# Two deformable convolutions on one core: the second and third stage in one block on one arena, near columns in PSUM

## The chip, the cores and the metric

The kernel runs on one core of a Trainium2 chip. The metric is device time in microseconds (us) for one launch. The kernel before takes 3503.86 us, the median of 3 runs (3488.39 to 3527.88).

Engines are named as in the profile: PE is TensorE's matmul, PEld its weight load, DVE is VectorE, ACT is ScalarE, POOL is GpSimd, SP is SyncE, which only issues transfers here. "Granted clock" (PEclk) is the share of TensorE's full clock of 2.4 GHz that the chip granted; 0.50 is its lower level of 1.2 GHz.

## What is computed

x has 8 images of 512 channels and 52 x 52 pixels in fp32. Two modulated deformable convolutions follow each other, each with batch norm and a leaky relu of slope 0.1, and x is added at the end:

```python
def _dcnv2(x, w_off, b_off, w, b, k, pad):
    om = conv(x, w_off) + b_off                 # offsets and mask: 3 * k * k channels
    oy, ox, mask = om[:, :P], om[:, P:2 * P], sigmoid(om[:, 2 * P:])
    val = _bilinear(x, oy + base_y, ox + base_x) * mask[:, None]
    return jnp.einsum('ncphw,ocp->nohw', val, w) + b
h = _bn_lrelu(_dcnv2(x, w_off1, b_off1, w1, b1, 1, 0), ...)   # 512 -> 256 channels, 1 x 1
h = _bn_lrelu(_dcnv2(h, w_off2, b_off2, w2, b2, 3, 1), ...)   # 256 -> 512 channels, 3 x 3, 9 taps
return x + h
```

The bilinear sample of a pixel and a tap is a weighted sum of four neighbours, each a row of all channels.

## The kernel before

The 21632 pixels of all images are 169 tiles of 128. There are three stages, and a barrier of all engines stands between each two of them.

Stage 1 (to about 312 us) multiplies x by the 1 x 1 weights, which may go ahead of the sampling, and writes the product to a table in HBM; a row of the table holds the 256 values of a pixel and those of the pixel below. Products in fp32 are made of three products of a high and a low part, here and in stage 3.

Stage 2 (L492 to L855) works tile by tile. POOL issues an indirect gather (L603) that brings, for 128 pixels, 1024 values each (512 KB): two table rows, "near" and "far", each of two lines. There are 8 slots for these (SLOTS). ACT scales the near columns into PSUM (L669), DVE adds the far ones (L771, one input in the slot and one in PSUM), and two more operations of DVE (L784, L792) add the two lines. Out of the result come the second table (table2, written in 13 chunks from ACT's queue) and, by a small convolution on TensorE, the plan of stage 3: table rows and four weights for each pixel and tap, computed in chunks by DVE (L817 to L835) and ACT (L714 to L721) and written to HBM by SP (L592).

Stage 3 (L858 to L1154) works on 43 "supers": 41 of 4 tiles (512 pixels), one of 3 and one of 2. Each has 9 taps. A unit is one tile of one tap; there are 1521. For each unit:

- POOL issues the gather (L1011) into one of 18 slots (GATHERS); it waits for `sampled` of the unit 18 before.
- ACT `scale_near` (L1024) scales the near columns in their slot, 128 x 512.
- DVE `add_far` (L1070) adds the scaled far columns to them, in the slot.
- ACT `scale_line` (L1031), two units behind, scales the first line into `val`; DVE `add_line` (L1077), three units behind, adds the second one, and counts `sampled`.

For each tap, that is after four units: TensorE transposes `val` (8 matmuls, L1129) into one of two buffers of `psum_val`; ACT `upper` (L1037) rounds that into `val_hi`; DVE `lower` (L1084) writes the rest into `val_lo`; TensorE `multiply` (24 matmuls of 128 x 512, L1142) adds to `psum_acc`. TensorE's order is transposes of tap r, then multiply of tap r-2. For each super: `evacuate` (L1046, ACT) four times, `relu` (L1091) and `residual` (L1101) on DVE four times each, during steps 4 and 5 of the next super (EVACUATE, RELU, RESIDUAL); SP stores the result, loads 1 MB of x for the residual (L970) and the plan of a super (L962).

Every engine's order in stage 3 is written out by hand (`position`, each engine's `step`): a round of 18 taps, one turn of it unrolled, then a loop over 19, then the rest unrolled. In ACT's and DVE's step r, `upper` and `lower` belong to tap r-3. PSUM holds 4 banks of psum_acc and 2 x 2 of psum_val.

## Time and profile before

| | |
|---|---|
| median of 3 runs | 3503.86 us |
| the profiled execution, as timed | 3499.36 us |
| its span in the trace | 3497.6 us |
| its mean granted clock | 0.941 |
| stage 1, stage 2, stage 3 | to about 312, to about 692, to the end |
| PE / DVE / ACT / POOL busy | 90% / 79% / 71% / 65% |
| gathers (POOL's queue) | 891 MB of 1127 MB moved |

The page gives busy time by engine and the costliest groups of instructions; the trace answers questions on a stretch of time, an engine or a line. Times in rows are us from the span's start. "Idle before, releaser" says how long the engine had stood before a group and what ended most of it; "issue" means that it waited for nothing that the profile shows. A busy share over the whole span mixes three stages with different limits.

### The profile page before, as it was taken

The numbers are of one execution on the slowest core, as the hardware profiler recorded it, in microseconds if no ns is written. First come the engines' busy times: TensorE is split into PE (matmuls) and PEld (weight loads), VectorE is DVE, ScalarE is ACT, GpSimd is POOL, SyncE is SP. The second block draws the span as 40 slices with busy tenths as digits, with TensorE's granted clock in tenths as the row PEclk, the third lists the DMA queues.
The fourth block names the chain that finished last, engine by engine and source line by source line (L and its number), as shares of the span: only waits on it lengthen the run. The fifth ranks groups of instructions, "written<-read, shape, count | busy, mean of one in ns | idle before, by whom it ended". The sixth has DMA issues, their size and how long they took to land.

```text
span 3497.6 us, 53440 instructions
## 1 busy us (share of the span) xinstructions
PE 3137.9 (90%) x15660; PEld 2521.7 (72%) x15660; DVE 2777.2 (79%) x4851; ACT 2490.6 (71%) x4737; POOL 2274.0 (65%) x1701
## 2 busy tenths in 40 slices
PE   6996888769889899999899899989989989989998
PEld 6995444357778778777677777777778768778878
DVE  6546999677779789888788787888779778788976
ACT  4565777567668678777677787777768668678865
POOL 0002444277777778887787787877777786787873
PEclk9998999979999999999899999999999899999999
DMA  9998999788998999989898998988998898998985
GB/s 309 327 337 289 396 393 375 286 333 297 328 333 290 326 343 323 340 322 335 308 323 295 333 336 295 356 294 308 341 341 303 322 341 292 329 338 302 350 318 177
DMA packets 455983, 1126.69 MB, mean 322 GB/s; under 512 B 42716, under 2 KB 201564, under 8 KB 455696
## 3 DMA queue, kind: packets, MB, share of 16 engines
q0 software_dynamic: 244672, 891.09, 70.5%
q1 hardware_dynamic: 122960, 145.46, 12.2%
q10 hardware_dynamic: 88192, 88.61, 7.4%
q14 instruction: 131, 1.07, 0.1%
q8 instruction: 28, 0.46, 0.1%
HBM read 987.98 MB, written 137.04 MB: 322 GB/s over the span
## 4 chain that ended last, share of the span: by engine, by line
PE 66%; issue 8%; DVE 3%; DMA 1%; another core or an unknown queue 1%; ACT 1%; POOL 0%; DVEq 0%; ACTq 0%; POOLq 0%
PE psum_acc L1142 56%; PE psum_val L1129 9%; DMA gather<-table,plan_in 1%; DVE gather L1070 1%; DVE val L1077 1%; ACT gather L1024 1%; DVE val_lo L1084 0%; DVE z_sb L1091 0%; ACT val L1031 0%; POOL gather L1011 0%; DVE stage L1101 0%; ACT z_sb L1046 0%; ACT val_hi L1037 0%; DMA plan_in<-plan 0%
## 5 line engine op out<-in xcount | busy, mean ns | idle before, releaser
L1011 POOL DMA_INDIRECT gather<-table,plan_in x1521 | 2108.3, 1386 | 687.2 <-issue 427.5
L1070 DVE SCALAR_TENSOR_TENSOR gather<-gather,plan_in 128x512 f32<-128x512 f32 x1521 | 1131.3, 744 | 524.9 <-ACT gather L1024 391.4
L1142 PE MATMUL psum_acc<-val_hi,w_hi 128*128 128x512 f32 (+2 forms) x3096 | 1259.8, 407 | 57.5 <-issue 50.1
L1142 PE MATMUL psum_acc<-val_lo,w_hi 128*128 128x512 f32 (+2 forms) x3096 | 1225.9, 396 | 45.9 <-issue 44.5
L1142 PE MATMUL psum_acc<-val_hi,w_lo 128*128 128x512 f32 (+2 forms) x3096 | 1227.7, 397 | 43.7 <-issue 42.4
L1024 ACT ACTIVATE gather<-gather,plan_in 128x512 f32<-128x512 f32 x1521 | 1088.3, 716 | 209.2 <-DMA gather<-table,plan_in 152.6
L1031 ACT ACTIVATE val<-gather,plan_in 128x256 f32<-128x256 f32 x1521 | 760.5, 500 | 146.3 <-DVE gather L1070 135.2
L1142 PEld LDWEIGHTS psum_acc<-val_hi,w_hi 128*128 128x128 f32 x3096 | 598.9, 193 | 190.9 <-issue 77.0
L1142 PEld LDWEIGHTS psum_acc<-val_hi,w_lo 128*128 128x128 f32 x3096 | 597.4, 193 | 186.1 <-issue 67.1
L1077 DVE SCALAR_TENSOR_TENSOR val<-gather,plan_in,val 128x256 f32<-128x256 f32 x1521 | 724.7, 476 | 0.0
L1142 PEld LDWEIGHTS psum_acc<-val_lo,w_hi 128*128 128x128 f32 x3096 | 599.2, 194 | 164.1 <-issue 58.4
L1037 ACT ACTIVATE val_hi<-psum_val 128x1024 fp32r<-128x1024 f32 (+2 forms) x387 | 386.3, 998 | 271.5 <-remote 239.7
L1129 PE MATMUL psum_val<-ident,val 128*128 128x128 f32 x3042 | 422.6, 279 | 99.0 <-issue 93.0
L1129 PEld LDWEIGHTS psum_val<-ident,val 128*128 128x128 f32 x3042 | 363.8, 143 | 171.9 <-issue 126.8
L1084 DVE TENSOR_TENSOR val_lo<-psum_val,val_hi 128x1024 fp32r<-128x1024 f32 (+2 forms) x387 | 463.1, 1197 | 5.0 <-ACT val_hi L1037 4.8
L603 POOL DMA_INDIRECT area_b<-table,area_c x169 | 160.8, 952 | 433.8 <-issue 304.8
L631 PE MATMUL psum_t<-area_a,area_c 128*96 128x408 f32 (+1 forms) x624 | 247.7, 521 | 0.0
L326 PE MATMUL psum_t<-w_hi,val_hi 128*128 128x260 f32 x676 | 199.7, 295 | 39.9 <-DVE val_lo L450 39.2
L450 DVE TENSOR_TENSOR val_lo<-area_a,val_hi 128x512 fp32r<-128x512 f32 x169 | 115.5, 691 | 122.2 <-ACT val_hi L344 122.2
L1046 ACT ACTIVATE z_sb<-psum_acc,bias 128x512 f32<-128x512 f32 (+2 forms) x172 | 116.2, 677 | 126.4 <-PE psum_acc L1142 72.0
L326 PE MATMUL psum_t<-w_lo,val_hi 128*128 128x260 f32 x676 | 194.2, 287 | 0.0
L326 PE MATMUL psum_t<-w_hi,val_lo 128*128 128x260 f32 x676 | 194.1, 287 | 0.0
(92 smaller groups left out, 1882.7 us busy)
## 6 DMA issues: line engine op xcount, KB each, us to landing
stage<-x SPq DMA_DIRECT2D x68, 512.0 KB
out<-stage SPq DMA_DIRECT2D x136, 256.0 KB
area_a<-x SPq DMA_DIRECT2D x68, 384.0 KB, 6.5
gather<-table,plan_in POOLq DMA_INDIRECT x1521
table<-y_stage ACTq DMA_DIRECT2D x26, 896.0 KB, 6.8
table<-y_stage ACTq DMA_DIRECT2D x26, 768.0 KB, 6.1
table<-area_a ACTq DMA_DIRECT2D x14, 896.0 KB
area_a<-x SPq DMA_DIRECT2D x22, 512.0 KB, 4.8
```

The source lines that it names most:

```text
L326: last = nc.tensor.matmul(y_bank(j), a[:, X_SLOT[j], k, :], b[:, k, :], start=(k == 0 and a is x_hi and b is w1_hi), stop=(k == KT1 - 1 an ...
L603: nc.gpsimd.indirect_dma_start(gather1[:, t % SLOTS, :], None, table1, bass.IndirectOffsetOnAxis(ap=index1[:, t:t + 1], axis=0))\
L631: last = nc.tensor.matmul(out_rows[:, :, to:to + w], woff_sb[:, kt, dx, :], h_rows[:, :, at:at + w], start=(nth == 0 and kt == 0), stop=(n ...
L1011: nc.gpsimd.indirect_dma_start(gather2[:, slot(r, i), :], None, table2, bass.IndirectOffsetOnAxis(ap=row.bitcast(u32), axis=0))\
L1024: nc.scalar.activation(near, near, ACT.Identity, scale=weight(r, i, 0)).then_inc(near_scaled, 1)
L1031: nc.scalar.activation(val[:, r % VALS, i, :], gather2[:, slot(r, i), 0:C_MID], ACT.Identity, scale=weight(r, i, 2)).then_inc(line_scaled, 1)
L1037: nc.scalar.activation(val_hi[:, r % VALS, :, 0:n], psum_val[:, r % 2, :, 0:n], ACT.Identity).then_inc(hi_ready, 1)
L1070: nc.vector.scalar_tensor_tensor(out=near, in0=gather2[:, slot(r, i), 2 * C_MID:4 * C_MID], scalar=weight(r, i, 1), in1=near, op0=ALU.mult ...
L1077: nc.vector.scalar_tensor_tensor(out=v, in0=gather2[:, slot(r, i), C_MID:2 * C_MID], scalar=weight(r, i, 3), in1=v, op0=ALU.mult, op1=ALU. ...
L1084: nc.vector.tensor_tensor(val_lo[:, r % VALS, :, 0:n], psum_val[:, r % 2, :, 0:n], val_hi[:, r % VALS, :, 0:n].bitcast(f32), ALU.subtract)\
L1129: last = nc.tensor.transpose(psum_val[:, r % 2, kt, i * P:(i + 1) * P], val[:, r % VALS, i, kt * P:(kt + 1) * P], ident[:, :])
L1142: last = nc.tensor.matmul(psum_acc[:, oc, 0:n], a[:, w, oc * P:(oc + 1) * P], b[:, r % VALS, kt, 0:n], start=(w == 0 and a is w2_hi and b ...
```

## The change

Stage 2 and stage 3 become one block: each engine runs its program of stage 2 and then that of stage 3, with no barrier between them and without ACT's and SP's waits for all writes in between (SP keeps its wait ahead of the loads of x). One SBUF tensor, `arena`, holds the buffers of both stages. The first eight gathers of stage 3 go to the slots that stage 2 frees; they wait for these slots, for the plan and for the first four chunks of table2, and read only its first rows. The ninth waits for all of table2 and for the last plan operation. SP loads the plans of the first two supers after plan chunk 1.

In stage 3 the near columns are scaled into PSUM (`psum_near`, 2 banks), and `add_far` reads them there and still writes the slot. psum_val goes from two buffers to one, val_hi and val_lo from three to two. TensorE's order becomes transposes of tap r, then multiply of tap r-1; `upper` and `lower` of step r belong to tap r-2; evacuate, relu and residual move one step ahead.

```diff
+                    if c == 1:
+                        sp.wait_ge(plan_written, 16)
+                        for s in range(2):
+                            load_plan(sp, s)
...
-                for buffer in range(2):
-                    for half in range(2):
-                        act.wait_ge(table_written[buffer][half], len(range(buffer, CHUNKS, 2)) * 32)
...
-            EVACUATE = {4: {0: 0, 1: 1, 2: 2, 3: 3}}
-            RELU = {4: {2: 0, 3: 1}, 5: {0: 2, 1: 3}}
-            RESIDUAL = {4: {3: 0}, 5: {0: 1, 1: 2, 2: 3}}
+            EVACUATE = {3: {0: 0, 1: 1, 2: 2, 3: 3}}
+            RELU = {3: {2: 0, 3: 1}, 4: {0: 2, 1: 3}}
+            RESIDUAL = {3: {3: 0}, 4: {0: 1, 1: 2, 2: 3}}
...
+                        elif u < SLOTS:
+                            if u == 0:
+                                for b in range(2):
+                                    for half in range(2):
+                                        pool.wait_ge(table2_written[b][half], FIRST_CHUNKS // 2 * 32)
+                            pool.wait_ge(sampled1, TILES - SLOTS + u + 1)
+                        elif u == SLOTS:
+                            for b in range(2):
+                                for half in range(2):
+                                    pool.wait_ge(table2_written[b][half], len(range(b, CHUNKS, 2)) * 32)
+                            pool.wait_ge(chain2, PLACES)
...
                     act.wait_ge(gathered[slot(r, i)], landings(it, r, i))
-                    near = gather2[:, slot(r, i), 0:2 * C_MID]
-                    nc.scalar.activation(near, near, ACT.Identity, scale=weight(r, i, 0)).then_inc(near_scaled, 1)
+                    if not isinstance(it, int) or unit(r, i) >= NEARS:
+                        act.wait_ge(lines_ready, units_to(it, r, i) - NEARS)
+                    nc.scalar.activation(psum_near[:, unit(r, i) % NEARS, :], landing(r, i)[:, 0:2 * C_MID],
+                                         ACT.Identity, scale=weight(r, i, 0)).then_inc(near_scaled, 1)
...
-                        if i == 1 and exists(it, r - 3):
-                            upper(it, r - 3)
+                        if i == 2 and exists(it, r - 2):
+                            upper(it, r - 2)
...
-                    nc.vector.scalar_tensor_tensor(out=near, in0=gather2[:, slot(r, i), 2 * C_MID:4 * C_MID],
-                                                   scalar=weight(r, i, 1), in1=near,
+                    nc.vector.scalar_tensor_tensor(out=landing(r, i)[:, 0:2 * C_MID],
+                                                   in0=landing(r, i)[:, 2 * C_MID:4 * C_MID],
+                                                   scalar=weight(r, i, 1), in1=psum_near[:, unit(r, i) % NEARS, :],
                                                    op0=ALU.mult, op1=ALU.add).then_inc(lines_ready, 1)
...
-                        if i == 2 and exists(it, r - 3):
-                            lower(it, r - 3)
+                        if i == 2 and exists(it, r - 2):
+                            lower(it, r - 2)
...
-                    if exists(it, r - 2):
-                        pe.wait_ge(lo_ready, taps_to(it, r - 2))
+                    if exists(it, r - 1):
+                        pe.wait_ge(lo_ready, taps_to(it, r - 1))
...
-                    if exists(it, r - 2):
-                        multiply(it, r - 2)
+                    if exists(it, r - 1):
+                        multiply(it, r - 1)
```

In the order below a row is one instruction or a run of like ones: line, operation, output and inputs by the program's names, shape, the semaphores waited for, and the count. TensorE at the start of stage 3, before:

```order
L1121 UNCONDITIONAL_BRANCH [waits barrier_Pool_Activation_PE_DVE_SP_release]
L1129 MATMUL psum_val<-ident,val 128x128 [waits sampled3]
L1129 MATMUL psum_val<-ident,val 128x128 x7
L1129 MATMUL psum_val<-ident,val 128x128 [waits sampled3]
L1129 MATMUL psum_val<-ident,val 128x128 x7
L1129 MATMUL psum_val<-ident,val 128x128 [waits lo_ready,sampled3]
L1129 MATMUL psum_val<-ident,val 128x128 x7
L1142 MATMUL psum_acc<-val_hi,w_hi 128x512 [waits lo_ready]
```

The same place in the changed kernel, where psum_t is the one PSUM tensor and L669, L1146 and L1159 are the offset convolution's last step, the transposes and the matmuls:

```order
L669 MATMUL psum_t<-arena 128x27 x3
L1146 MATMUL psum_t<-ident,arena 128x128 [waits sampled3]
L1146 MATMUL psum_t<-ident,arena 128x128 x7
L1146 MATMUL psum_t<-ident,arena 128x128 [waits lo_ready,sampled3]
L1146 MATMUL psum_t<-ident,arena 128x128 x7
L1159 MATMUL psum_t<-val_hi,w_hi 128x512 [waits lo_ready]
```

The barrier's branch is gone, and two groups of transposes instead of three stand ahead of the first matmuls; the wait for lo_ready comes at the second group.

POOL from the end of stage 2 on, before:

```order
L603 DMA area_b<-table,area_c 128x1024 [waits sampled] x161
L492 UNCONDITIONAL_BRANCH
L1000 UNCONDITIONAL_BRANCH [waits barrier_Pool_Activation_PE_DVE_SP_gather]
L1011 DMA gather<-table,plan_in 128x1024 [waits plan_loaded_0]
L1011 DMA gather<-table,plan_in 128x1024 x17
L1011 DMA gather<-table,plan_in 128x1024 [waits sampled3] x18
```

And in the changed kernel, where sampled1 counts stage 2's finished tiles and L1029 is stage 3's gather:

```order
L624 DMA arena<-table,arena 128x1024 [waits sampled1] x161
L1029 DMA arena<-table,plan_in 128x1024 [waits table2_written_b1,table2_written_a1,sampled1,table2_written_b0,plan_loaded_0,table2_written_a0]
L1029 DMA arena<-table,plan_in 128x1024 [waits sampled1] x7
L1029 DMA arena<-table,plan_in 128x1024 [waits table2_written_b1,chain2,table2_written_a1,table2_written_a0,table2_written_b0]
L1029 DMA arena<-table,plan_in 128x1024 x9
```

Eight gathers now stand behind stage 2's slots and part of table2, and the wait for all of table2 stands at the ninth.

DVE from one `lower` to the next in stage 3, before:

```order
L1084 TENSOR_TENSOR val_lo<-psum_val,val_hi 128x1024 [waits hi_ready]
L1070 SCALAR_TENSOR_TENSOR gather<-gather,plan_in 128x512 [waits near_scaled]
L1077 SCALAR_TENSOR_TENSOR val<-gather,plan_in,val 128x256 [waits line_scaled]
L1070 SCALAR_TENSOR_TENSOR gather<-gather,plan_in 128x512 [waits near_scaled]
L1077 SCALAR_TENSOR_TENSOR val<-gather,plan_in,val 128x256 [waits line_scaled]
```

And in the changed kernel (L1102 lower, L1087 add_far, L1095 add_line; `val` is in the arena):

```order
L1102 TENSOR_TENSOR val_lo<-psum_t,val_hi 128x1024 [waits hi_ready]
L1087 SCALAR_TENSOR_TENSOR arena<-arena,plan_in,psum_t 128x512 [waits near_scaled]
L1095 SCALAR_TENSOR_TENSOR arena<-arena,plan_in 128x256 [waits line_scaled]
L1087 SCALAR_TENSOR_TENSOR arena<-arena,plan_in,psum_t 128x512 [waits near_scaled]
L1095 SCALAR_TENSOR_TENSOR arena<-arena,plan_in 128x256 [waits line_scaled]
```

The order of DVE's forms is the same; add_far's second input has moved to PSUM, and the tap of `lower` is one later.

## Rows read from the trace of the kernel before

**Rows 1.** The page, parts 1 and 5: busy us, count, mean ns, idle before.

```profile
PE 3137.9 (90%) x15660; PEld 2521.7 (72%) x15660; DVE 2777.2 (79%) x4851; ACT 2490.6 (71%) x4737; POOL 2274.0 (65%) x1701
...
L1011 POOL DMA_INDIRECT gather<-table,plan_in x1521 | 2108.3, 1386 | 687.2 <-issue 427.5
L1070 DVE SCALAR_TENSOR_TENSOR gather<-gather,plan_in 128x512 f32<-128x512 f32 x1521 | 1131.3, 744 | 524.9 <-ACT gather L1024 391.4
...
L1024 ACT ACTIVATE gather<-gather,plan_in 128x512 f32<-128x512 f32 x1521 | 1088.3, 716 | 209.2 <-DMA gather<-table,plan_in 152.6
```

**Rows 2.** Chain that ended last, 1015 to 1075 us: start, us, what.

```profile
1016.63 0.87 PE psum_val L1129 x8
1017.50 5.47 PE psum_acc L1142 x24
...
1029.87 1.09 PE psum_val L1129 x8
...
1042.59 0.58 PE psum_acc L1142
1043.18 0.82 issue
...
1050.20 1.71 PE psum_val L1129 x8
...
1059.10 0.87 PE psum_val L1129 x8
```

**Rows 3.** Timeline where stage 3 starts: start, us, instructions, idle before.

```profile
689.68 0.49 DVE L835 TENSOR_TENSOR plan_sb<-area_c 128x126 f32<-128x126 f32 x2 [1.42 <-ACT area_c L721]
...
702.46 0.72 ACT L1024 ACTIVATE gather<-gather,plan_in 128x512 f32<-128x512 f32 x1 [12.81 <-DMA gather<-table,plan_in]
...
712.79 1.97 PE L1129 MATMUL psum_val<-ident,val 128*128 128x128 f32 x8 [27.38 <-issue]
```

**Rows 4.** Windows: us; PE, PEld, DVE, ACT, POOL busy; PEclk, DMA share, GB/s.

```profile
400.00:600.00 200.00, 172.53 (x723) 95.62 (x722) 187.30 (x440) 150.58 (x343) 89.19 (x95) 0.97 1.02 384
1020.00:1030.00 10.00, 9.44 (x47) 7.59 (x46) 7.13 (x13) 6.66 (x12) 7.87 (x8) 1.00 1.03 400
1040.00:1050.00 10.00, 5.06 (x10) 2.49 (x10) 0.00 (x0) 0.31 (x1) 5.55 (x6) 0.50 1.03 407
1408.00:1430.00 22.00, 21.85 (x109) 18.05 (x108) 17.67 (x30) 17.10 (x30) 17.69 (x15) 1.00 1.00 376
```

**Rows 5.** The gathers by line: duration ns min/median/max, first and last start.

```profile
L1011 POOL DMA_INDIRECT gather<-table,plan_in x1521: 937/1154/3280, 695.4 to 3450.7; - x191
L603 POOL DMA_INDIRECT area_b<-table,area_c x169: 937/939/1118, 311.5 to 655.2; - x169
```

**Rows 6.** Timeline of POOL, 1500 to 1511 us.

```profile
1502.82 1.41 POOL L1011 DMA_INDIRECT gather<-table,plan_in  x1 [0.30 <-issue]
...
1507.26 1.50 POOL L1011 DMA_INDIRECT gather<-table,plan_in  x1 [0.30 <-issue]
```

**Rows 7.** Timeline of DVE, the same stretch.

```profile
1502.67 0.74 DVE L1070 SCALAR_TENSOR_TENSOR gather<-gather,plan_in 128x512 f32<-128x512 f32 x1
...
1507.19 0.74 DVE L1070 SCALAR_TENSOR_TENSOR gather<-gather,plan_in 128x512 f32<-128x512 f32 x1
1507.85 0.48 DVE L1077 SCALAR_TENSOR_TENSOR val<-gather,plan_in,val 128x256 f32<-128x256 f32 x1
1508.24 0.75 DVE L1070 SCALAR_TENSOR_TENSOR gather<-gather,plan_in 128x512 f32<-128x512 f32 x1
```

**Rows 8.** Instructions by line and form: busy us, mean ns, idle before.

```profile
L1084 DVE TENSOR_TENSOR val_lo<-psum_val,val_hi 128x1024 fp32r<-128x1024 f32 x369 | 448.4, 1215 | 0.0
L1037 ACT ACTIVATE val_hi<-psum_val 128x1024 fp32r<-128x1024 f32 x369 | 373.7, 1013 | 256.4 <-remote 239.7 <-PE psum_val L1129 15.4 <-issue 1.2
L771 DVE SCALAR_TENSOR_TENSOR area_b<-area_b,area_c,psum_t 128x512 f32<-128x512 f32 x169 | 125.1, 740 | 18.2 <-ACT psum_t L669 17.5 <-issue 0.5
L669 ACT ACTIVATE psum_t<-area_b,area_c 128x512 f32<-128x512 f32 x169 | 113.8, 673 | 24.5 <-issue 13.8 <-DVE area_b L766 4.5 <-DMA area_b<-table,area_c 4.2
L1091 DVE SCALAR_TENSOR_TENSOR z_sb<-z_sb 128x512 f32<-128x512 f32 x164 | 111.8, 682 | 0.0
```

More of the change, by code:

```diff
@@ L154, in deformable_kernel @@
         offsets1 = offsets1_flat.rearrange("p (t v) -> p t v", t=TILES)
-        psum_t = early.enter_context(nc.psum_tensor("psum_t", [P, 8 * 512], f32))
+        psum_t = ctx.enter_context(nc.psum_tensor("psum_t", [P, 8 * 512], f32))
+        psum_acc = psum_t[:, 0:4 * 512].rearrange("p (k n) -> p k n", k=KT1)
+        psum_val = psum_t[:, 4 * 512:6 * 512].rearrange("p (k n) -> p k n", k=KT2)
+        psum_near = psum_t[:, 6 * 512:8 * 512].rearrange("p (v n) -> p v n", v=NEARS)
         gather_cleared = sem("gather_cleared")
+        sampled1 = sem("sampled1")
+        chain2 = sem("chain2")
+        table2_written = [[sem(f"table2_written_{half}{b}") for half in "ab"] for b in range(2)]
+        plan_written = sem("plan_written")
+        plan_loaded = [sem(f"plan_loaded_{b}") for b in range(2)]
+        BAND_COUNT = CHUNKS * len(BANDS)
+        CHAIN = 7
+        PLACES = CHUNKS * (CHAIN + 1)
         def offsets_of(tiles):
@@ L511, in deformable_kernel @@
             turned = sem("turned")
-            table_written = [[sem(f"table2_written_{half}{b}") for half in "ab"] for b in range(2)]
             grid_loaded = [sem(f"grid_loaded_{b}") for b in range(2)]
@@ L661, in _, with on_scalar @@
                         turn(BAND_AT[t - PLACED])
-            @block.scalar
-            def _(act):
+            def on_scalar(act):
                 def near(t):
@@ L710, in hats @@
                     n = plan_tiles(c)
-                    act.wait_ge(chain, c * (CHAIN + 1) + 5)
+                    act.wait_ge(chain2, c * (CHAIN + 1) + 5)
                     if c:
@@ L835, in modulate @@
                         last = nc.vector.tensor_tensor(planned(c, n, 2 + v), axis(hat, n, 0), m, ALU.mult)
-                    last.then_inc(chain, 1)
+                    last.then_inc(chain2, 1)
                 for t in range(TILES + 1):
@@ L855, in _, with third_stage @@
                     modulate(c)
-        early.close()
-        psum_acc = ctx.enter_context(nc.psum_tensor("psum_acc", [P, KT1, BLOCK_PX], f32))
-        psum_val = ctx.enter_context(nc.psum_tensor("psum_val", [P, 2, KT2, BLOCK_PX], f32))
-        gather2 = sb("gather2", [P, GATHERS, 4 * C_MID])
-        val = sb("val", [P, VALS, GROUP_TILES, C_MID])
-        plan_in = sb("plan_in", [P, 2, GROUP_TILES, PLAN])
-        stage = sb("stage", [P, 2, KT1, BLOCK_PX])
-        z_sb = sb("z_sb", [P, KT1, BLOCK_PX])
-        with ExitStack() as phase:
-            def sem(name):
-                return phase.enter_context(nc.semaphore(name))
-            plan_loaded = [sem(f"plan_loaded_{b}") for b in range(2)]
+            return on_sync, on_gpsimd, on_tensor, on_scalar, on_vector
+        def third_stage():
             x_loaded = [sem(f"residual_loaded_{b}") for b in range(2)]
@@ L1005, in step @@
                     for i in range(tiles_of(r)):
-                        if not isinstance(it, int) or unit(r, i) >= GATHERS:
+                        u = unit(r, i)
+                        if not isinstance(it, int) or u >= GATHERS:
                             pool.wait_ge(sampled, units_to(it, r, i) - GATHERS)
+                        elif u < SLOTS:
[9 more added lines that the diff above has]
+                            pool.wait_ge(chain2, PLACES)
+                        rows = table2
+                        if isinstance(it, int) and u < SLOTS:
+                            rows = table2[0:FIRST_ROWS, :]
                         pool.sem_inc(gather_cleared, 1)
@@ L1150, in step, with _ @@
                         transpose(it, r)
-                    if exists(it, r - 2):
-                        multiply(it, r - 2)
-                position(pe, step, after=2)
+                    if exists(it, r - 1):
+                        multiply(it, r - 1)
+                position(pe, step, after=1)
+            return on_sync, on_gpsimd, on_tensor, on_scalar, on_vector
+        programs = (second_stage(), third_stage())
+        block = ctx.enter_context(nc.Block())
+        @block.sync
+        def _(sp):
+            for program in programs:
+                program[0](sp)
+        @block.gpsimd
+        def _(pool):
+            for program in programs:
+                program[1](pool)
+        @block.tensor
+        def _(pe):
+            for program in programs:
+                program[2](pe)
+        @block.scalar
+        def _(act):
+            for program in programs:
+                program[3](act)
+        @block.vector
+        def _(dve):
+            for program in programs:
+                program[4](dve)
 PLAN_STEPS_1 = 11
```

148 lines of the change are left out of this document (74 added, 74 removed).

## The prediction

> **What bounds the kernel now.** I read the page first: its head and the costliest groups [rows 1]. The span is 3497.6 us, TensorE is busy for 90% of it, and no other engine is above 79%. That alone says little about any one stage, so next I read the chain of work that ended last over one stretch of stage 3 [rows 2]. A reader sees there the unit of the stage: 8 transposes (0.87 us) and 24 matmuls (5.47 us), 6.35 us with rounding from one tap's transposes to the next. In that rhythm TensorE never waits. What would stage 3 be if it kept it? Its first transposes start at 712.79 [rows 3]. 41 supers of 9 taps are 369 x 6.35 = 2343 us; the 3-tile and the 2-tile super take three quarters and a half of a tap, 9 x 4.8 + 9 x 3.2 = 72; the last evacuation, relu, residual and store some 14 (an estimate). That ends at 3142. The span ends at 3497.6, so about **355 us of stage 3 are lost**.
>
> The same chain shows how: from 1033.7 to 1050 TensorE goes on one matmul at a time, 0.58 us each (in the rhythm: 5.47/24 = 0.23), with 0.8 us of "issue" after every second one. Two taps that begin at 1029.87 and 1050.20 stand 20.3 us apart, and from there to the next, at 1059.10, it is 8.9: 16.5 us more than two taps need. 355/16.5 is about 21 such stretches. The windows [rows 4] show the state around one: before it, in 1020 to 1030, POOL issues 8 gathers in 10 us, the DMA share is 1.03 at 400 GB/s; inside it DVE does nothing and the granted clock is 0.50, the lower of the two levels. The other engines stand because TensorE stands, and it waits for nothing that the profile names.
>
> What goes ahead of such a stretch? Full DMA queues alone are not enough: in 1408 to 1430 the share is 1.00 with 15 gathers in 22 us (0.68 per us), and TensorE is busy for 21.85 of 22; in 200 us of stage 2 it is 1.02, with gathers at 95 in 200 us [rows 4]. The slow stretch comes with POOL at 0.8 per us, that is, POOL **catching up** on empty slots. It has to catch up since it is too slow in the rhythm. Its mean gather takes 1386 ns [rows 1], median 1154, minimum 937; in stage 2 median 939 [rows 5]. With 0.30 us between gathers [rows 6], a tap of four costs 4 x 1.69 = 6.74 us, over TensorE's 6.35. The 18 slots run down and ACT meets gathers that haven't landed.
>
> Why is a gather slow? Lay POOL [rows 6] beside DVE [rows 7]. The gather at 1507.26 takes 1.50 and ends at 1508.76; the far sum at 1507.19 ends at 1507.93, and 1508.76 - 0.94 is 1507.82. The gather at 1502.82 ends at 1504.23, 0.94 after 1503.29, where the far sum of 1502.67 ends (1503.41). So a gather that finds a far sum running seems to start its 0.94 us about 0.12 before that sum ends. L1070 and L1077 read two tensors in SBUF; L771 of stage 2 (in1 in PSUM) runs beside gathers of median 939 ns.
>
> **The change part by part.**
> *Near columns in PSUM.* L1070 x1521 becomes the form of L771, L1024 that of L669. Stage 2 has both: 740 against 744 ns, 673 against 716 [rows 1, 8]. So nothing is lost, and 1521 x 43 ns of ACT lie off the path. What it takes away is the hold. A gather is then held by L1077 at most, 0.48 us long; its price lies between 0.94 and 0.94 + 0.36 = 1.30. L1077 takes about a third of DVE's time, so I take 1.05, nearer the lower end. POOL then needs 4 x (1.05 + 0.30) = 5.4 us per tap (5.0 to 6.4 at the ends), under 6.35, and follows TensorE at 4/6.35 = 0.63 gathers per us, below the 0.68 that did no harm. In the Trainium skill, "SBUF — State Buffer", section "Who interferes with whom", a DVE instruction with two SBUF inputs contends with a GpSimd instruction that reads SBUF, and one with at most one does not; the rows agree. The same section infers that descriptor generation needs the pair's write interface, which two-input sums leave free: by that the gathers would not have been held, and the change would free nothing; the sum would then be rival C's, 3537, where the rows give 3225; the 1.50 us gather speaks against it. If the rows hold, most of the 355 us goes.
>
> *Depth 2 to 1.* PSUM pays with one psum_val buffer, so transposes of tap r wait for lower of tap r-1. Transposes end; then upper 1.01, lower 1.22, a far sum 0.66 (issue to issue) and a line sum of half a us (0.40 issue to issue: 1.06 a unit) [rows 7, 8], 3.4 us, or 3.75 with the gaps between engines. The matmuls that run meanwhile take 5.47, so 1.7 us are left and most taps pay nothing. If that cover were gone each tap would pay what it is late. Once per super it goes: 4 relus and 4 residuals of 682 ns (0.60 issue to issue) come to DVE, seven of them between two lower sums. That lap of DVE is 4 x 1.06 + 1.13 + 7 x 0.60 = 9.6 us against 6.35. Laid out from the end of one transpose group: upper and lower are done at 2.3 us, the far and the line sum at 3.4; three more units (3.2) and seven relus and residuals (4.2) make 10.8, the next lower 11.9, far and line 13.1. Transposes were due at 6.35 + 5.47 = 11.8. That is 1.3 us per super, which two taps of depth hide now. 41 x 1.3 = **53 us lost** (bounds 0 and 41 x 3.2 = 131, the whole excess). This counts that upper and lower stand three units earlier in their engines' order; at the old place they would end 3 x 1.06 later, and every tap would pay.
>
> *ACT's new wait.* Near of unit u waits for the far sum of u-2. The line operation behind it waits for that one already, so only one near of run-ahead is lost: nothing, while ACT needs less than TensorE: four pairs of some 1.0 (0.67 and a line operation on half the columns) and 1.01, 5 us per tap.
>
> *One block.* Now DVE's last plan operation starts at 689.68, the first gather issues at 695.4 [rows 5], the first near starts at 702.46, transposes at 712.79 [rows 3]. After, the first eight gathers fall in POOL's free time behind 655.2 [rows 5], and near 0 follows ACT's last hat at about 689.7. Seven units of about 1.1 us lead to the first transposes at 697.6, 15.2 earlier. Transfers give nearly the same: eight gathers of 0.52 MB at 407 GB/s are 10.3 us, and the rest starts some 5 earlier, right behind DVE's plan operation of 689.68: 15. **15 us gained**, bounds 5 (only the earlier issue) and 23 (all of 689.7 to 712.8). POOL's longer waits queue only its own gathers.
>
> *Sum.* 3497.6 - 15 - 355 + 53 = 3181. The first filling still issues gathers back to back with 2 MB of x beside them, so one slow stretch stays: +16; and I leave 25 for one or two more where DVE catches up behind a super's relus. 3222 in span, 1.8 more as timed (3499.36 for 3497.6). The profiled execution lies 4.5 under the median of the runs, 3503.86, so I say **3225 us**. With the bounds of the terms: 3160 to 3300.
>
> **The rivals.**
> *B, short stretches in every super.* After the 1.3 us stall DVE and ACT make up the lateness at 5.4 us per tap, 4/5.4 = 0.74 gathers per us for two taps, above 0.68. If each super then loses 5 us (a third of a stretch), 41 x 5 = 205 less the 25: 3405 (3300 to 3470). For it: 0.74 lies between the harmless and the harmful rate. Against: 11 us is short beside the 10 us and more of 0.8 that went ahead at 1020.
> *C, the hold stays or is not the cause.* The slow stretches stay as they are: 3497.6 - 15 + 53 + 1.8 = 3537, 1% over. For it: about 21 stretches in 20 rounds of the loop could also come from the loop. Against: the two gathers above, whose ends go by the end of a far sum, and stage 2. The inference quoted from the Trainium skill's "SBUF — State Buffer" leads here.
> *D, slower.* The one psum_val buffer is the mechanism. If the slow stretches stay, TensorE enters and leaves each with one tap less in store, at most 6.35 us: with half of it 21 x 3.2 = 67 more than C, 3604 (to 3670 with all). It decides wherever gathers keep ACT from having near ready when lower ends, and from about 1.7 us of lateness per tap. Against: it needs the hold to stay.
>
> **How the numbers follow.** The chances: likeliest case 0.55, B 0.23, C 0.10, D 0.10, and 0.02 below 3160. The range takes in the likeliest and B and reaches to the edge of C: 3160 to 3500. A change within 1% (3469 to 3539) is about what can't be told from none. Faster by over 1% are the likeliest case, B and what lies below: 0.80, of which I put 0.02 (B's upper end) inside 1%; slower are D and half of C, 0.15; 0.07 are left.
>
> **What would show it.** Right: gathers of stage 3 with a median near 1.0 us and few above 1.3; POOL waiting for slots (for L1095) instead of for issue; ACT's waits on gathers and on transposes gone; granted clock 1.00 nearly throughout; one gap of 1 to 2 us at TensorE per super behind the relus; first transposes near 697. Wrong: gathers that still take 1.2 to 2 us (C), TensorE's 0.58 us matmuls with issue between after each super (B), or transposes that wait for L1102 in most taps (D).

## The result, and the profile after

The changed kernel takes 3476.57 us, the median of 36 runs (3449.76 to 3516.23); the kernel before takes 3523.54 us in its 36 runs (3488.39 to 3546.44). The ratio is 0.9878, 95% interval 0.9859 to 0.9897: 1.2% faster, where 8% was forecast. The profiled execution has a span of 3472.6 us against 3497.6. Ratios and their intervals, here and below, are of executions in the faster of two states, medians and ranges of all, so that a ratio need not be the quotient of two medians.

The page of the changed kernel, parts 1 and 5 (as in [rows 1]: busy us, share, count; then busy us and mean ns, idle before and its main releaser):

```profile
PE 3113.0 (90%) x15660; PEld 2509.1 (72%) x15660; DVE 2768.5 (80%) x4851; ACT 2500.7 (72%) x4737; POOL 1684.0 (48%) x1701
...
L1029 POOL DMA_INDIRECT arena<-table,plan_in x1521 | 1518.3, 998 | 1245.7 <-DVE arena L1095 740.4
...
L1087 DVE SCALAR_TENSOR_TENSOR arena<-arena,plan_in,psum_t 128x512 f32<-128x512 f32 x1521 | 1123.9, 739 | 26.2 <-issue 14.2
L1042 ACT ACTIVATE psum_t<-arena,plan_in 128x512 f32<-128x512 f32 x1521 | 1044.0, 686 | 126.5 <-DVE arena L1087 77.0
L1102 DVE TENSOR_TENSOR val_lo<-psum_t,val_hi 128x1024 fp32r<-128x1024 f32 (+2 forms) x387 | 465.2, 1202 | 480.0 <-ACT val_hi L1056 332.6
L1056 ACT ACTIVATE val_hi<-psum_t 128x1024 fp32r<-128x1024 f32 (+2 forms) x387 | 389.5, 1007 | 539.2 <-remote 352.2
```

The gathers are what was forecast: 998 ns on the mean against 1386 in [rows 1], and POOL now stands idle for slots. Its share fell from 65% to 48%. By line (duration ns min/median/max, first and last start), beside [rows 5]:

```profile
L1029 POOL DMA_INDIRECT arena<-table,plan_in x1521: 937/942/1955, 664.4 to 3426.4; - x191
...
  DVE arena L1095: 740.4, 617
...
  ACT psum_t L1042: 3.2, 3
```

POOL waits 740 us for freed slots, and ACT waits 3.2 us for gathers. So the whole effect on POOL came, and the time hardly moved. Where does it go now? The changed kernel's chain of work at one place (start, us, what):

```profile
1136.27 0.49 ACT arena L1050
1136.76 5.18 another core or an unknown queue
1141.97 1.04 ACT val_hi L1056
```

And the timelines of ACT and of TensorE there:

```profile
1141.97 1.03 ACT L1056 ACTIVATE val_hi<-psum_t 128x1024 fp32r<-128x1024 f32 x1 [5.20 <-remote]
```

```profile
1136.52 1.03 PE L1146 MATMUL psum_t<-ident,arena 128*128 128x128 f32 x8
1137.31 0.48 PE L1159 MATMUL psum_t<-val_hi,w_hi 128*128 128x512 f32 x1
...
1142.63 0.39 PE L1159 MATMUL psum_t<-val_hi,w_lo 128*128 128x512 f32 x1
1145.43 0.76 PE L1146 MATMUL psum_t<-ident,arena 128*128 128x128 f32 x5 [2.41 <-DVE arena L1095]
```

ACT's upper (L1056) waits for the transposes alone. They are over at 1137.55 (1136.52 + 1.03), yet upper starts at 1141.97. "Remote" means that the semaphore rose at that moment, while the instruction that raises it had ended long before: **TensorE's update of `transposed` came 4.4 us late**. TensorE itself goes on through 24 matmuls in its usual rhythm until 1143.02. Meanwhile DVE's `lower` comes late for want of `upper`:

```profile
1143.03 1.22 DVE L1102 TENSOR_TENSOR val_lo<-psum_t,val_hi 128x1024 fp32r<-128x1024 f32 x1 [4.92 <-ACT val_hi L1056]
```

Behind it in DVE's order stands the line sum (L1095) that the next transposes wait for, and so TensorE stands for 2.4 us. ACT's own and DVE's updates are on time: of those of stage 3 that the trace recorded, none is over 0.02 us behind its instruction.

The sign was there before too. In the kernel before, ACT's timeline at the place of [rows 2] reads:

```profile
1049.69 1.02 ACT L1037 ACTIVATE val_hi<-psum_val 128x1024 fp32r<-128x1024 f32 x1 [13.73 <-remote]
```

The transposes it waits for are those of 1029.87 in [rows 2]: an update 18.7 us late. The "remote 239.7" of [rows 8] was in the prediction's own rows.

At the boundary the timeline after reads (against [rows 3]):

```profile
699.55 1.28 ACT L1042 ACTIVATE psum_t<-arena,plan_in 128x512 f32<-128x512 f32 x2
699.68 0.49 DVE L850 TENSOR_TENSOR plan_sb<-arena 128x126 f32<-128x126 f32 x2 [1.42 <-ACT arena L740]
...
701.07 0.94 POOL L1029 DMA_INDIRECT arena<-table,plan_in  x1 [19.60 <-DVE plan_sb L850]
...
707.24 1.97 PE L1146 MATMUL psum_t<-ident,arena 128*128 128x128 f32 x8 [11.83 <-DVE arena L1095]
```

From the last plan operation to the first transposes it is 7.6 us, where it was 23.1: 15.5 gained. But that operation itself stands 10.0 later in this execution, so the transposes start only 5.5 earlier.

### The profile page after: what moved, and what is told of

It reads as the page before. It is cut to its first block, busy times and chain, and to the rows that moved or that the text cites. A ratio compares the mean times of both kernels' runs of the same rounds, so it can differ in the third digit from the quotient of the medians.

```text
span 3472.6 us, 53601 instructions
## 1 busy us (share of the span) xinstructions
PE 3113.0 (90%) x15660; PEld 2509.1 (72%) x15660; DVE 2768.5 (80%) x4851; ACT 2500.7 (72%) x4737; POOL 1684.0 (48%) x1701
## 4 chain that ended last, share of the span: by engine, by line
PE 30%; DVE 21%; issue 18%; ACT 12%; another core or an unknown queue 8%; ACTq 1%; DVEq 0%; DMA 0%; POOLq 0%
PE psum_t L1159 21%; DVE arena L1087 8%; DVE arena L1095 5%; ACT arena L1050 5%; PE psum_t L1146 4%; ACT psum_t L1042 4%; PE psum_t L651 3%; ACT val_hi L1056 2%; DVE z_sb L1109 2%; DVE val_lo L1102 2%; DVE arena L786 1%; DVE arena L807 1%; DVE arena L799 1%; PE psum_t L636 1%
## 5 line engine op out<-in xcount | busy, mean ns | idle before, releaser
L1029 POOL DMA_INDIRECT arena<-table,plan_in x1521 | 1518.3, 998 | 1245.7 <-DVE arena L1095 740.4
L1159 PE MATMUL psum_t<-val_hi,w_hi 128*128 128x512 f32 (+2 forms) x3096 | 1263.0, 408 | 101.9 <-ACT z_sb L1065 86.3
L1159 PE MATMUL psum_t<-val_hi,w_lo 128*128 128x512 f32 (+2 forms) x3096 | 1219.9, 394 | 4.5 <-issue 4.5
L1159 PE MATMUL psum_t<-val_lo,w_hi 128*128 128x512 f32 (+2 forms) x3096 | 1218.5, 394 | 3.5 <-issue 3.5
L1087 DVE SCALAR_TENSOR_TENSOR arena<-arena,plan_in,psum_t 128x512 f32<-128x512 f32 x1521 | 1123.9, 739 | 26.2 <-issue 14.2
L1042 ACT ACTIVATE psum_t<-arena,plan_in 128x512 f32<-128x512 f32 x1521 | 1044.0, 686 | 126.5 <-DVE arena L1087 77.0
L1102 DVE TENSOR_TENSOR val_lo<-psum_t,val_hi 128x1024 fp32r<-128x1024 f32 (+2 forms) x387 | 465.2, 1202 | 480.0 <-ACT val_hi L1056 332.6
L1056 ACT ACTIVATE val_hi<-psum_t 128x1024 fp32r<-128x1024 f32 (+2 forms) x387 | 389.5, 1007 | 539.2 <-remote 352.2
L1159 PEld LDWEIGHTS psum_t<-val_hi,w_hi 128*128 128x128 f32 x3096 | 596.3, 193 | 245.2 <-ACT z_sb L1065 116.8
L1050 ACT ACTIVATE arena<-arena,plan_in 128x256 f32<-128x256 f32 x1521 | 755.6, 497 | 0.0
L1095 DVE SCALAR_TENSOR_TENSOR arena<-arena,plan_in 128x256 f32<-128x256 f32 x1521 | 725.5, 477 | 0.0
L1159 PEld LDWEIGHTS psum_t<-val_hi,w_lo 128*128 128x128 f32 x3096 | 594.6, 192 | 129.2 <-issue 5.5
L1159 PEld LDWEIGHTS psum_t<-val_lo,w_hi 128*128 128x128 f32 x3096 | 597.5, 193 | 111.6 <-issue 5.5
L1146 PE MATMUL psum_t<-ident,arena 128*128 128x128 f32 x3042 | 409.0, 278 | 135.6 <-DVE arena L1095 130.6
L1146 PEld LDWEIGHTS psum_t<-ident,arena 128*128 128x128 f32 x3042 | 356.9, 143 | 209.6 <-issue 148.5
```

Of the source, the lines that this page charges most:

```text
L1029: nc.gpsimd.indirect_dma_start(landing(r, i)[:, :], None, rows, bass.IndirectOffsetOnAxis(ap=row.bitcast(u32), axis=0))\
L1042: nc.scalar.activation(psum_near[:, unit(r, i) % NEARS, :], landing(r, i)[:, 0:2 * C_MID], ACT.Identity, scale=weight(r, i, 0)).then_inc(n ...
L1050: nc.scalar.activation(val[:, r % VALS, i, :], landing(r, i)[:, 0:C_MID], ACT.Identity, scale=weight(r, i, 2)).then_inc(line_scaled, 1)
L1056: nc.scalar.activation(val_hi[:, r % 2, :, 0:n], psum_val[:, :, 0:n], ACT.Identity).then_inc(hi_ready, 1)
L1087: nc.vector.scalar_tensor_tensor(out=landing(r, i)[:, 0:2 * C_MID], in0=landing(r, i)[:, 2 * C_MID:4 * C_MID], scalar=weight(r, i, 1), in1 ...
L1095: nc.vector.scalar_tensor_tensor(out=v, in0=landing(r, i)[:, C_MID:2 * C_MID], scalar=weight(r, i, 3), in1=v, op0=ALU.mult, op1=ALU.add).t ...
```

## The experiments

Each is the changed kernel with one edit, or the kernel before where it says so. A single time stands where there is one run. The kernel before, run beside them, took 3442.02 to 3557.81 us, so a difference of 1% between single runs shows nothing; the differences that the argument rests on are over 7%. A `...` marks what is left out of a diff.

### First round: POOL's hold, bytes, number of updates

**near_in_sbuf** undoes the PSUM part: near is scaled in its slot again and add_far reads two SBUF tensors.

```diff
-nc.scalar.activation(psum_near[:, unit(r, i) % NEARS, :], landing(r, i)[:, 0:2 * C_MID], ...
+nc.scalar.activation(landing(r, i)[:, 0:2 * C_MID], landing(r, i)[:, 0:2 * C_MID], ...
-in1=psum_near[:, unit(r, i) % NEARS, :],
+in1=landing(r, i)[:, 0:2 * C_MID],
```

> The changed kernel with the near columns scaled in place in their slot again, so that add_far reads two SBUF tensors; all waits and the rest of the change stay. It undoes the part that frees POOL. First theory (the prediction's: POOL's hold is what costs): gathers at 1.3 to 1.4 us and about 150 us more than the changed kernel, 3600 or over. Theory T (the rate of gathers that TensorE bears is the limit, about 0.55 per us on the mean in both kernels): gathers slow down to 1.3 us, and the time moves by under 1.5%, 3430 to 3520.

Measured: 3510.49 us, ratio to before 1.0083 (1.0031 to 1.0134). Its gathers, by line:

```profile
L1029 POOL DMA_INDIRECT arena<-table,plan_in x1521: 939/1147/3282, 663.4 to 3464.1; - x191
```

The median is back at 1147 ns from 942 with nothing changed but where near lies. So the hold is real, and it is worth about 1% (3510 against 3473 of few_updates on the same chip, where the kernel before has a median of 3503.65), not 8%. TensorE's updates are late here too, in longer pieces: mostly about 8.5 us, about once in 9 taps.

**half_gather** brings half of each row.

```diff
-landing(r, i)[:, :], None, rows,
+landing(r, i)[:, 0:2 * C_MID], None, rows,
-in0=landing(r, i)[:, 2 * C_MID:4 * C_MID],
+in0=landing(r, i)[:, 0:2 * C_MID],
```

> The changed kernel, but each stage 3 gather brings only the near half of each row pair (2 KB instead of 4 KB for a pixel; add_far then adds the near columns to themselves, so part of the sample is left out). Count of gathers, of semaphores and of all compute instructions stays. Theory T (traffic): TensorE's semaphore updates come late where gathers go out at over about 0.6 per us because of the bytes they move; with half of the bytes the update of 'transposed' comes within 0.1 us of the last transpose, and of the 330 us lost in stage 3 only the relu stalls (about 60) stay: 3195 to 3230 us. Theory L (loop): the stalls belong to fixed places of the 18-tap loop: 3460 to 3480, updates still 4.3 us late. Theory N (number of gathers, not bytes): 3460 to 3480 as well.

Measured: 3477.04 us. Busy share of the DMA engines in 40 slices of the span, in tenths, changed kernel and this one:

```profile
DMA  9998999989989888998989998989988988888995
```

```profile
DMA  9998999956555655655555655655655656655653
```

```profile
ACT val_hi L1056 <- remote: 384.3, 90, 15.4
```

The transfers have half of the DMA engines' time to spare, and ACT still waits 384 us for late updates (352 in the changed kernel). Theory T falls.

**few_updates** and **few_updates_before** raise `multiplied` only in a super's last tap.

```diff
-                        last.then_inc(multiplied, 1)
+                        if k == TAPS - 1:
+                            last.then_inc(multiplied, 1)
...
```

> The changed kernel with the semaphore 'multiplied' raised only in a super's last tap, the only one that evacuate waits for: 172 updates instead of 1548. Theory Q (queue): 'transposed' is late because it stands behind up to three updates of 'multiplied', which take up to 2.9 us each in a bad stretch; alone it is at most 2.9 us late, of which 1.7 are hidden: 3330 to 3400 us. Theories T and L: the number of updates doesn't matter, 3460 to 3490.

> The same edit to the kernel before ('multiplied' raised only in a super's last tap). Theory Q: the 18 us stretches in which TensorE goes on one matmul at a time come from its updates backing up, so they shorten: 3300 to 3420 us. Theories T and L: no change, within 1% of before.

Measured: 3473.25 us (ratio to before 0.9893, 0.9818 to 0.9967) and 3514.92 us (1.0013, 0.9971 to 1.0055). No change in either, so `transposed` is not late because it stands behind the updates of `multiplied`.

### Second round: whose work it is

**sync_gathers** lets SP issue plain transfers of the same size in place of the gathers.

```diff
-nc.gpsimd.indirect_dma_start(landing(r, i)[:, :], None, rows,
-    bass.IndirectOffsetOnAxis(ap=row.bitcast(u32), axis=0))
+first = u % SLOTS * 2 * P
+sp.dma_start(landing(r, i)[:, :],
+    table2[first:first + 2 * P, :].rearrange("(p a) c -> p (a c)", a=2))
...
```

> The changed kernel, but stage 3's 1521 gathers are plain transfers of the same 512 KB (128 rows of 4 KB from fixed places of table2, so the sample is left out) that SP issues; POOL issues nothing in stage 3. x, plans and stores go by SP too, and the first eight gathers wait for the whole table. Theory P (POOL's gathers): TensorE's semaphore updates are late because POOL works on indirect gathers, whatever they move; without them the update of 'transposed' is within 0.1 us of the last transpose, and the 330 us shrink to the relu stalls: 3195 to 3240 us. Theory D (the number of the transfers' packets, 128 for each gather, from whatever queue): 3450 to 3500. Theory L (places of the 18-tap loop): 3450 to 3500, 4.3 us late.

Measured: 3211.02 us. From its page (part 1 and the slices of DMA) and its waits:

```profile
PE 3028.0 (94%) x15660; PEld 2464.0 (77%) x15660; DVE 2770.6 (86%) x4851; ACT 2501.5 (78%) x4737; POOL 165.2 (5%) x180
...
DMA  9998999979999999999999999999999999999994
```

```profile
ACT val_hi L1042 <- PE psum_t L1132: 277.6, 264, 2.7
```

The DMA engines are fuller than before, and there is no "remote" wait left: upper waits for transposes, never over 2.7 us. 265 us are gone with POOL's gathers.

**half_rows** gathers 64 rows instead of 128.

```diff
+lanes = P if isinstance(it, int) and u < GATHERS else P // 2
...
-landing(r, i)[:, :], None, rows,
+landing(r, i)[0:lanes, :], None, rows,
...
```

> The changed kernel, but from the 19th on each of stage 3's gathers brings 64 rows of 4 KB instead of 128 (the other 64 partitions keep old data, so half of the sample is left out). Number of POOL's instructions unchanged, packets and bytes halved. Half the bytes alone changed nothing. Theory P with a cost for each row that POOL works on, and theory D: late updates go away for the most part, 3195 to 3280 us. Theory P with a cost for each instruction: 3450 to 3490. Theory L: 3450 to 3490.

Measured: 3487.06 us. The gather itself takes little less (median 896 ns), so what costs goes with the gather, not with its rows:

```profile
L1030 POOL DMA_INDIRECT arena<-table,plan_in x1521: 885/896/2404, 662.9 to 3439.0; - x191
```

**no_x_out** leaves out x and the stores of stage 3.

```diff
-                    if s + 1 < SUPERS:
-                        load_x(s + 1)
-                    store(s - 1)
-                    sp.wait_ge(stored[(s - 1) % 2], stores[(s - 1) % 2])
...
```

> The changed kernel without stage 3's loads of x (but for the first two supers) and without its stores but for the last super, so the output is left out. Theory D: 17% fewer packets (about 1060 of 6240 a super), which is more than the 14% that the stage loses: 3200 to 3300 us. Theory P: x and stores aren't POOL's, 3440 to 3480. Theory L: 3440 to 3480.

Measured: 3453.41 us, 0.6% below the changed kernel's profiled execution (3474.43), far from the 3200 to 3300 of theory D, which falls.

**pe_unrolled** writes TensorE's stage 3 out.

```diff
-                position(pe, step, after=1)
+                for r in range(ALL_TAPS + 1):
+                    step(0, r)
```

> The changed kernel with TensorE's program of stage 3 written out for all 387 taps instead of a loop over rounds of 18; all other engines as they are. Theory L: the stalls leave their places in the round (taps 1, 5, 10 and 14 of 18) and the time falls by over 100 us, to under 3370. Theories P and D: still about 3460 to 3490, and TensorE's updates of 'transposed' still about 4 us late some four times in 18 taps.

Measured: 3475.68 us, and some 70 of 287 recorded updates are still over 2 us late. The loop has no part in it.

### Third round: a price for each gather, or a rate

**half_count** gathers for even slots only.

```diff
+                        if slot(r, i) % 2 and not (isinstance(it, int) and u < GATHERS):
+                            continue
                         pool.sem_inc(gather_cleared, 1)
...
```

> The changed kernel, but after the first 18 units POOL gathers only for units in even slots (about 770 gathers instead of 1521; odd slots keep old data, so half of the sample is left out). Theory P, as a fixed price for each gather (some 0.18 us of TensorE's time): half of the 275 us beyond the relu stalls stay, about 3340 us. Theory R (a rate: one gather per 1.81 us is what POOL's gathers and TensorE bear together, and below it nothing is lost): 385 us fewer are needed than there is time for, so only the relu stalls stay, about 3200 us.

Measured: 3196.54 us. Its gathers by line, and what upper waited for:

```profile
L1031 POOL DMA_INDIRECT arena<-table,plan_in x770: 936/1072/1248, 660.8 to 3148.5; - x193
```

```profile
ACT val_hi L1061 <- PE psum_t L1151: 181.8, 182, 2.7
```

No update is late. The 368 steps from one tap's transposes to the next, over the full supers, take 2396.5 us here and 2395.7 in sync_gathers, so half of the gathers cost TensorE no more than none. A fixed price for each gather would have left 140 us; nothing is left, so it is a **rate**.

**no_inc** issues the gathers without the increment ahead of them.

```diff
-                        pool.sem_inc(gather_cleared, 1)
-                position(pool, step)
+                for r in range(ALL_TAPS):
+                    step(0, r)
```

> The changed kernel with POOL's program of stage 3 written out for all taps and without the semaphore increment (gather_cleared, 1521 of them) ahead of each gather; nothing is left out of the computation. If that increment is what gets in the way of TensorE's updates: under 3300 us. If it is the gather itself: 3450 to 3490.

Measured: 3495.56 us, just above the range for the gather itself and nowhere near 3300. The increment isn't what gets in the way.

**upper_one_unit_later** gives the chain from transposes to transposes one unit more room.

```diff
-                        if i == 2 and exists(it, r - 2):
+                        if i == 3 and exists(it, r - 2):
...
```

> The changed kernel with upper and lower one unit later in ACT's and DVE's step (i == 3), behind the line sum that the next transposes need, so that a transposes' update may be 2.8 us late instead of 1.7 before TensorE waits. If TensorE's lateness comes in pieces of 4.3 us whatever happens: 1.1 us saved at each of some 72 late updates and of 41 relu stalls, about 120 us: 3340 to 3380. Theory R: the time is set by the rate of gathers, so what is saved at one place is lost in longer pieces: 3440 to 3480.

Measured: 3474.97 us (ratio to before 0.9813, 0.9751 to 0.9875). What is saved at one place comes back at another: ACT's waits for late updates grow to 445 us (352 in the changed kernel), and the time stays. The ratio is below the changed kernel's 0.9878, but the intervals overlap and the changed kernel did not run on this chip, so half a per cent of gain is neither shown nor excluded.

**sync_gathers_before** is the kernel before with the edit of sync_gathers.

> The kernel before with the edit of sync_gathers: SP issues plain transfers of the same size for stage 3's gathers, POOL issues none (sample left out). It shows what the one psum_val buffer costs where POOL is out of the way. By the prediction's sum: 53 us less for the relu stalls than sync_gathers (3211), but 15 more for the barrier, though sync_gathers' gathers wait for the whole table too, so 3155 to 3180 us; stage 3 from its first transposes to the end about 2430 us. If TensorE's 18 us stretches have a second cause: over 3300.

Measured: 3147.60 us. From its page, part 1:

```profile
PE 2996.4 (95%) x15660; PEld 2470.8 (79%) x15660; DVE 2764.3 (88%) x4851; ACT 2477.1 (79%) x4737; POOL 165.5 (5%) x180
```

The 368 steps from one tap's transposes to the next, over the full supers, take 2337 us, 6.35 each. That is the rhythm of [rows 2], with one step over 7 us (7.22) in all. The same steps take 2396 us in sync_gathers. The time is 7 us under the range that was expected; no second cause is left.

### Fourth round: of the gathers alone, or shared with TensorE

**matmuls_16** and **matmuls_8** leave out one and two of the three products.

```diff
-for a, b in ((w2_hi, val_hi), (w2_hi, val_lo), (w2_lo, val_hi)):
+for a, b in ((w2_hi, val_hi), (w2_hi, val_lo)):
...
```

> The changed kernel with 16 matmuls per tap instead of 24 (the product of w_lo and val_hi is left out, so the result is less exact). TensorE then needs 0.87 + 3.65 = 4.5 us per tap and is no longer the bound; DVE with about 5.4 per tap and 5.3 a super for relus and residuals (5.9 on the mean) is, some 3010 us in all. Theory R, the limit lies in POOL's gathers alone (one per 1.81 us): the time stays at 3460 to 3490. Theory S, the limit is shared by POOL's gathers and TensorE's own instructions: with a third fewer matmuls the stage gets faster, 3050 to 3350 us.

> The same with 8 matmuls per tap (only the high parts' product), 2.7 us per tap at TensorE. Theory R: still 3460 to 3490. Theory S: faster again than with 16, or DVE's pace, about 2950 to 3050 us, with TensorE's updates on time.

Measured: 3486.49 and 3450.05 us. With a third of the matmuls the page reads:

```profile
PE 2113.4 (61%) x9468; PEld 1589.6 (46%) x9468; DVE 2763.3 (80%) x4851; ACT 2490.2 (72%) x4737; POOL 1679.7 (49%) x1701
```

```profile
ACT val_hi L1056 <- remote: 467.0, 84, 12.1
```

TensorE has 39% of the span free, and the kernel is 0.7% faster, no more than such single runs differ by. That is 10 us under the range of theory R and 400 over that of theory S: the limit is not shared with TensorE's matmuls.

The trace gives one number for all of these; `us` is the profiled execution's time. The mean time from one gather of POOL to the next is that from the first start behind 690 us to the last, by the number of gathers between; the late updates are those of `transposed` over 2 us behind the last transpose's end, among the recorded ones (not all are recorded, the reset at the end counts as one, and a count of late ones can be off by one or two):

```
kernel                  us       us per gather   late / recorded
before                  3499.36  1.813            46 / 341
changed                 3474.43  1.802            72 / 296
near_in_sbuf            3511.51  1.828            48 / 286
half_gather             3477.04  1.802            77 / 317
half_rows               3487.06  1.813            83 / 338
no_x_out                3453.41  1.791            69 / 335
no_inc                  3495.56  1.818           109 / 256
upper_one_unit_later    3481.30  1.806            96 / 352
matmuls_8               3450.05  1.791            83 / 265
half_count              3196.54  3.221             0 / 297
sync_gathers            3211.02  none              0 / 388
sync_gathers_before     3147.60  none              0 / 388
```

Wherever POOL issues all 1521 gathers, they come one per 1.79 to 1.83 us on the mean; in the runs not listed it is 1.799 (few_updates), 1.803 (pe_unrolled), 1.816 (few_updates_before) and 1.819 (matmuls_16). That is the bound of stage 3: 1520 x 1.813 = 2755 us from the first gather at 695.4 to the last at 3450.7 in [rows 5]. Over any 200 gathers in a row behind 720 us the mean is 1.75 to 1.89 us in the changed kernel, while four in a row can come every 1.25 us. The interval alone only says again that these kernels take the same time. That the gathers set it follows from half_count and sync_gathers, where the loss goes away with them, and from matmuls_8, where it stays with TensorE idle. Where between 1.8 and 3.2 us the loss ends in stage 3 no run shows; in stage 2 the gathers come one per 2.1 us ([rows 4]), and there 2 of the 213 updates of TensorE that were recorded in the changed kernel are over 1 us late, none over 2.7.

The granted clock (the last but two of the numbers below) is not what limits the stage. Stage 3 of the kernel before, the changed kernel, sync_gathers and matmuls_8, as windows in the form of [rows 4]:

```profile
690.00:3455.00 2765.00, 2524.86 (x12039) 2058.30 (x12040) 2244.00 (x3724) 2030.63 (x3562) 2108.28 (x1521) 0.94 0.90 322
690.00:3430.00 2740.00, 2495.86 (x12068) 2044.77 (x12067) 2235.46 (x3728) 2042.98 (x3569) 1510.60 (x1513) 0.97 0.90 323
690.00:3170.00 2480.00, 2415.64 (x12083) 2003.47 (x12082) 2239.76 (x3731) 2045.29 (x3572) 0.00 (x0) 0.99 0.96 359
690.00:3410.00 2720.00, 1511.56 (x6039) 1141.69 (x6037) 2230.15 (x3728) 2033.29 (x3569) 1506.45 (x1513) 0.77 0.89 325
```

Between 0.97 and 0.99 lie 2% of the stage, at most some 55 us of the 265 (an estimate), and at 0.77 matmuls_8 takes no longer.

## Why the prediction was wrong

The direction was right and the size was wrong: 1.2% where 8% was forecast. 3476.57 us lies at the far end of the stated range, 3160 to 3500, where none of my cases had its time (B ended at 3470, C stood at 3537): that it lies inside is luck. The sum's last step is off by 3 us as well: 3222 + 1.8 + 4.5 is 3228.

- *Near columns in PSUM.* The terms held: gathers of 998 ns mean where 1050 was taken, L1087 739 ns and L1042 686 ns where 740 and 673 were. POOL is freed, waits for slots, and ACT's waits on gathers are gone, three of the signs of being right; but ACT's waits on transposes are not gone, and the granted clock is 0.965, not 1.00. The rule of the Trainium skill, "SBUF — State Buffer", section "Who interferes with whom", on two SBUF inputs agrees with near_in_sbuf (median 1147 against 942 ns); its inference that such sums leave descriptor generation alone does not hold for these gathers, which also read their row numbers from SBUF.
- *The step that failed* is the sentence after that: "follows TensorE at 4/6.35 = 0.63 gathers per us, below the 0.68 that did no harm". 0.68 was read from one stretch of 22 us, and 0.8 from the stretch ahead of a stall. What the runs show is a bound on the mean, one gather per 1.8 us or 0.55 per us, with short stretches above it allowed. 0.63 is over it. TensorE's rhythm needs one gather per 6.35/4 = 1.59 us; 1.81 - 1.59 = 0.22 us each, times 1521, is 335 us: the loss that I had put down to POOL's slow gathers.
- *What bounds the kernel now* named the wrong cause. I took "The other engines stand because TensorE stands" for the order of things; ACT stood for an update that TensorE's finished transposes had not yet sent. The loss stayed: the 368 steps took 2681 us before and 2670 after, where 2337 are possible, so of the 355 us 344 lie in them before and 333 are still there.
- *Depth 2 to 1, 53 us.* Right as a term: with POOL out of the way the single psum_val buffer costs 2396 - 2337 = 59 us in the full supers. In the changed kernel it seems to be absorbed in the main, since a stall at a super gives the gathers time that they need anyway. No run isolates this: near_in_sbuf, which is the change without its PSUM part, has 1.828 us per gather where the kernel before has 1.813.
- *One block, 15 us.* Right at its place (15.5), but stage 2 ended 10.0 later in the profiled execution. In the profiled execution of few_updates_before the first transposes start at 720.7, 8 later than in that of the kernel before with the same stage 2, so part of this is the spread between executions. In the thirteen profiled executions with the change the last plan operation starts at 696 to 709, in the three without it at 690, 690 and 698. So the change seems to add some us to stage 2, which the prediction put at nothing; why stays open.
- *The rivals.* C, "the hold stays or is not the cause", had the right half: not the cause. Its price of 3537 added the 53 us to an unchanged loss; under a rate they would be absorbed in the main. near_in_sbuf is its other half, the hold that stays, and took 3510. B came nearest in price, with 3470 at its upper end, and a loss in nearly every super is what the changed kernel shows. But B starts from the stall behind the relus, and the kernel before, which has none to speak of (one step over 7 us with POOL out of the way), loses as much. D, slower, did not happen.

Where does the gain come from? Between the two profiled executions it is 25 us, and these can be followed; the medians of 36 runs lie 47 apart, and of the rest no trace tells. The first eight gathers are issued from 664.4 on, while stage 2 runs, so 1513 instead of 1521 stand behind the boundary: 8 x 1.8 = 14.4 us. The ninth starts at 701.07 where the first stood at 695.4, which gives back 5.7 in this execution. The mean interval went from 1.8127 to 1.8024, some 15 us over all. Of that last piece no run shows the cause; near_in_sbuf (1.828, one edit apart) suggests that a POOL that isn't held uses the rate a little better.

None of the versions beats the changed kernel by more than the runs can tell: few_updates and upper_one_unit_later, with the whole computation, stand at 3473 and 3475.

## What to carry to other kernels

When a stage loses the same time in every version, look for a count that is the same in every version and divide: 2755 us by 1521 gathers was there before any experiment. A wait that ends long after the named instruction did ("remote" on one core) is a reading of its own, and must be explained before the engine that seems to stand is blamed. And a rate that did no harm in one stretch of 22 us says nothing about the mean that can be kept up.

## What the runs showed of the hardware

POOL's indirect gathers have a bound on their mean rate, about one per 1.8 us here, in executions that were all profiled. It depends neither on bytes (2 or 4 KB for a row), rows (64 or 128), the load of the DMA engines, the number of matmuls, nor the loop; at one per 3.2 us, or with plain transfers of the same size from SP, nothing of it is seen. It shows at another engine than the one that issues: POOL issues on time, and TensorE's semaphore updates come late, some 4.3 us at a time in the changed kernel, 8.5 with near in SBUF, up to 20.5 in the kernel before, where TensorE in the end goes on one matmul at a time. By what path a gather holds up TensorE's updates no run shows. Where POOL gathers, part of the records of `transposed` are missing (296 of 387 in the changed kernel; 297 in half_count, where none is late; none with SP's transfers), so the recording of the profile may itself share that path. Each run here comes with a span from such records, and what the rate would be without them stays open.
